# A two-layer perceiver: the first attention walked in pairs of tiles, and the expert gate and up products split in three

### What does this kernel compute?

```python
def reference(x, ctx_1024, ...):
    # H=16 query heads, 4 key heads, D=64; q and k are rms-normed; softmax over 1024 context rows
    x = x + _L0_xattn_ref(ctx_1024, _layernorm(x, axis=-1), ...)
    x = x + _L0_attn_ref(_layernorm(x, axis=-1), ...)      # decaying scan and a small MLP
    x = x + _L0_ffn_ref(_layernorm(x, axis=-1), ...)       # first mixture: 8 experts, top 2
    x = x + _L1_xattn_ref(_layernorm(x, axis=-1), ctx_1024, ctx_1024, ...)   # 16 heads of 16
    x = x + _L1_attn_ref(_layernorm(x, axis=-1), ...)
    x = x + _L1_ffn_ref(_layernorm(x, axis=-1), ...)
    return x

def _L0_xattn_ref(inputs, latent, wq, wk, wv, wo, q_norm_w, k_norm_w):
    ...
    scores = jnp.einsum('bkgqd,bksd->bkgqs', q, k)
    attn = jax.nn.softmax(scores.astype(jnp.float32), axis=-1).astype(q.dtype)
    out = jnp.einsum('bkgqs,bksd->bkgqd', attn, v)
    out = out.reshape(B, H, S_q, D).transpose(0, 2, 1, 3).reshape(B, S_q, H * D)
    return out @ wo.T

def _L1_ffn_ref(x, gate_w, gate_b, shared_wg, shared_wu, shared_wd, experts_wg, experts_wu, experts_wd):
    ...                                                    # 16 experts, top 2, and a shared one
    def _mlp(x, wg, wu, wd):
        return jnp.einsum('bsi,id->bsd', jax.nn.silu(x @ wg) * (x @ wu), wd)
    router_logits = jax.nn.sigmoid(x @ gate_w + gate_b)
    expert_values, expert_indices = jax.lax.top_k(router_logits, k=TOP_K)
    expert_values = expert_values / jnp.sum(expert_values, axis=-1, keepdims=True)
    hg = jnp.einsum('bsd,edi->bsei', x, experts_wg)
    hu = jnp.einsum('bsd,edi->bsei', x, experts_wu)
    all_outputs = jnp.einsum('bsei,eid->bsed', jax.nn.silu(hg) * hu, experts_wd)
    selected = jnp.take_along_axis(all_outputs, expert_indices[..., None], axis=2)
    expert_weighted = jnp.sum(expert_values[..., None] * selected, axis=2)
    return x + _mlp(x, shared_wg, shared_wu, shared_wd) + expert_weighted
```

### What was edited?

Three things change. In the first attention the last eight of the 16 tiles go in pairs: TensorE makes the scores of two tiles after one another, then turns one tile, multiplies two quarters of values, and turns the other; ScalarE and VectorE follow that order. In the second mixture the products of gate and up of experts 5 to 16 (twelve of 17) become three F32R products each of rounded parts, hi x hi, lo x hi and hi x lo. The parts of their weights are made by GpSimd during the second attention, the parts of zT by ScalarE and VectorE ahead of the experts. The wait for all of the weights' loads becomes a wait for each pair of experts.

```diff
--- before.py
+++ after.py
@@ -35,12 +35,14 @@
 G0 = H0 // HK0
 H1, D1 = 16, 16
 TILES = B * H0 // 2
+PAIRS_FROM = (4, TILES // 2)
 K1W = KT * 3 * 64
 KV1W = K1W + D
 FF = 512
 E0, F0 = 8, 128
 E1, F1 = 16, 128
 AHEAD = 3
+SPLIT_FROM = 5
 LN_EPS, RMS_EPS = 1e-5, 1e-6
 FAR = -1e30
 
...
@@ -196,6 +202,10 @@
         sm = new("sm", [P, 400])
         half = new("half", [P, 16])
         hid = place("hid", [P, AHEAD + 1, 2, P], F32, r_p)
+        wgu_lo = place("wgu_lo", [P, E1 + 1, KT, 2 * F1], F32R, r_ctx)
+        r_spare = r_ctx + 4 * ((E1 + 1) * KT * 2 * F1 + 4 * KT * D)
+        wgu_hi = [place(f"wgu_hi{n}", [P, KT, 2 * F1], F32R, (r_spare, r_wo0, r_q_hi)[n // 4] + n % 4 * 4 * KT * 2 * F1)
+                  for n in range(E1 + 1 - SPLIT_FROM)]
         assert top[0] <= nc.sbuf_usable_end, (top[0], nc.sbuf_usable_end)
 
         banks = [ctx.enter_context(nc.psum_tensor(f"bank{i}", [P, 512], F32)) for i in range(4)]
@@ -329,7 +339,7 @@
             for n in range(9):
                 sp.wait_ge(sem("score1"), n + 1)
                 es = slice(2 * n, min(2 * n + 2, E1 + 1))
-                load("wgu", wgu[:, es], t["wgu"][:, es])
+                load(f"wgu{n}", wgu[:, es], t["wgu"][:, es])
             sp.wait_ge(sem("score1"), TILES)
             load("wdn", wdn[:], t["wdn"])
             sp.wait_ge(sem("exp_sum"), E1 + 1)
@@ -422,7 +432,8 @@
                 split1(kT1_hi[:, ft, at:at + 512], kT1_lo[:, ft, S + at:S + at + 512],
                        kT1[:, ft, S + at:S + at + 512], "k_split1", n)
 
-            for g in range(3):
+            def scale_values(g):
+
                 b, hf = divmod(g, 2)
                 pool.wait_ge(sem("inv_all"), 4 + g + 1)
                 if g >= 1:
@@ -433,6 +444,23 @@
                                               ALU.add), "pv_biased1", g + 1)
                 pool.tensor_tensor(oT[:, hf, b, :], turned_v[:, 0:T], turned_v[:, T:2 * T],
                                    ALU.add).then_inc(sem("pv_read1"), 1)
+
+            def split_expert(n):
+
+                loaded(pool, f"wgu{(n + SPLIT_FROM) // 2}")
+                then(pool, pool.tensor_copy(wgu_hi[n][:], wgu[:, n + SPLIT_FROM]), "wgu_split", 2 * n + 1)
+                pool.tensor_tensor(wgu_lo[:, n + SPLIT_FROM], wgu[:, n + SPLIT_FROM], wgu_hi[n][:].bitcast(F32),
+                                   ALU.subtract).then_inc(sem("wgu_split"), 1)
+
+            for n in range(6):
+                split_expert(n)
+            scale_values(0)
+            for n in range(6, 10):
+                split_expert(n)
+            scale_values(1)
+            for n in range(10, E1 + 1 - SPLIT_FROM):
+                split_expert(n)
+            scale_values(2)
 
             for name in ROOTS[ROOTS.index("lnE"):]:
                 rsqrt(name)
@@ -658,19 +686,39 @@
                 if part == 3:
                     mm.then_inc(sem(f"pv{l}"), 1)
 
+            def values(l, n):
+
+                g, part = divmod(n, 4)
+                if part == 0:
+                    inv_spread(l, g)
+                pv(l, g, part)
+
             def attention(l):
-                for i in range(TILES + 6):
-                    if i < TILES and (l == 1 or i >= 2):
+
+                for i in range(2 * PAIRS_FROM[l]):
+                    if l == 1 or i >= 2:
                         score(l, i)
                     if l == 1 and i == 1:
                         v1_mm(14, 15)
-                    if 2 <= i < TILES + 2:
+                    if i >= 2:
                         p_turn(l, i - 2)
                     if i >= 6:
-                        g, part = divmod(i - 6, 4)
-                        if part == 0:
-                            inv_spread(l, g)
-                        pv(l, g, part)
+                        values(l, i - 6)
+                for p in range(PAIRS_FROM[l], TILES // 2):
+                    if p > PAIRS_FROM[l]:
+                        p_turn(l, 2 * p - 3)
+                    score(l, 2 * p)
+                    score(l, 2 * p + 1)
+                    p_turn(l, 2 * p - 2)
+                    values(l, 2 * p - 6)
+                    values(l, 2 * p - 5)
+                if PAIRS_FROM[l] < TILES // 2:
+                    p_turn(l, TILES - 3)
+                p_turn(l, TILES - 2)
+                values(l, TILES - 6)
+                p_turn(l, TILES - 1)
+                for n in range(TILES - 5, TILES):
+                    values(l, n)
 
             oT_flat = oT[:].rearrange("p k b t -> p (k b t)")[:, 0:D]
 
@@ -855,14 +903,25 @@
                    KT).then_inc(sem("gate_mm"), 1)
             for n in range(E1 + 1 + AHEAD):
                 if n <= E1:
-                    if n == 0:
-                        pe.wait_ge(sem("dma_wgu"), 9 * 16)
+                    if n < SPLIT_FROM:
+                        loaded(pe, f"wgu{n // 2}")
+                    else:
+                        pe.wait_ge(sem("wgu_split"), 2 * (n - SPLIT_FROM) + 2)
+                    if n == SPLIT_FROM:
+                        pe.wait_ge(sem("z_hi"), 1)
+                        pe.wait_ge(sem("z_lo"), 1)
                     if n > AHEAD:
                         pe.wait_ge(sem("exp_h"), n - AHEAD)
+                    parts = [(wgu[:, n], zT)]
+                    if n >= SPLIT_FROM:
+                        hi = wgu_hi[n - SPLIT_FROM]
+                        parts = [(hi, zT_hi), (wgu_lo[:, n], zT_hi), (hi, zT_lo)]
                     for gu in range(2):
-                        mm = linear(gu_bank(n)[:, gu * P:(gu + 1) * P],
-                                    lambda k: wgu[:, n, k, gu * F1:(gu + 1) * F1],
-                                    lambda k: zT[:, k, :], KT)
+                        for m, (w, z) in enumerate(parts):
+                            for k in range(KT):
+                                mm = pe.matmul(gu_bank(n)[:, gu * P:(gu + 1) * P], w[:, k, gu * F1:(gu + 1) * F1],
+                                               z[:, k, :], start=(m == 0 and k == 0),
+                                               stop=(m == len(parts) - 1 and k == KT - 1))
                     mm.then_inc(sem("exp_gu"), 1)
                 if n >= AHEAD:
                     m = n - AHEAD
@@ -955,17 +1014,25 @@
                 act.activation(inv_all[:, 0:n], inv_bank(g)[:, 0:n], ACT.Copy).then_inc(sem("inv_all"), 1)
 
             def attention(l):
-                for i in range(TILES + 4):
-                    if i >= 10 and i % 4 == 2:
+                pairs = 2 * PAIRS_FROM[l]
+                for i in range(pairs):
+                    if i in (10, 14):
                         inv_read(l, (i - 10) // 4)
-                    if i == TILES + 3:
-                        inv_read(l, 3)
-                    if 2 <= i < TILES + 2:
+                    if i >= 2:
                         pt_even(l, i - 2)
-                    if i < TILES:
-                        exp(l, i)
+                    exp(l, i)
                     if l == 1 and i < 2:
                         v1_copy(14 + i)
+                for i in range(pairs, TILES):
+                    if i in (10, 14):
+                        inv_read(l, (i - 10) // 4)
+                    if i > pairs:
+                        pt_even(l, i - 3)
+                    exp(l, i)
+                for i in range(TILES - (2 if pairs == TILES else 3), TILES):
+                    pt_even(l, i)
+                inv_read(l, 2)
+                inv_read(l, 3)
 
             loaded(act, "wkv0")
             act.activation(wkv_hi[0][:], wkv_raw[0][:], ACT.Copy).then_inc(sem("wkv_split0"), 1)
@@ -1057,6 +1124,8 @@
             act.wait_ge(sem("att_v"), 1)
             act.activation(att_v, banks[0][:, 0:D], ACT.Copy).then_inc(sem("att_v_sb"), 1)
 
+            act.wait_ge(sem("kept"), nth(KEPT, "lnF"))
+            act.activation(zT_hi[:], zT[:], ACT.Copy).then_inc(sem("z_hi"), 1)
             act.wait_ge(sem("g_logit"), 1)
             act.activation(s_("g_tanh", E1), s_("g_logit", E1), ACT.Tanh, scale=0.5).then_inc(sem("g_tanh"), 1)
             for n in range(E1 + 1):
@@ -1181,19 +1250,35 @@
                          "pv_read1", g + 1)
 
             def attention(l):
-                for i in range(TILES + 7):
-                    if i < TILES and (l == 1 or i >= 2):
+                for i in range(2 * PAIRS_FROM[l]):
+                    if l == 1 or i >= 2:
                         row_max(l, i)
                     if l == 1 and i == 1:
                         dve.tensor_tensor(x_bias[:], xs[:], row("bo1"), ALU.add).then_inc(sem("x_bias0"), 1)
-                    if i == TILES + 1:
-                        inv_sum(l, 3)
-                    if 2 <= i < TILES + 2:
+                    if i >= 2:
                         pt_odd(l, i - 2)
-                    if i >= 5 and i % 4 == 1 and i < TILES:
+                    if i in (5, 9, 13):
                         inv_sum(l, (i - 5) // 4)
-                    if i >= 10 and i % 4 == 2 and (l == 0 or i == TILES + 6):
```

(31 more changed lines are left out.)

### Where does the old version spend its time?

The page is one execution under the profiler, slowest core; times in us unless marked ns, Lnnn a source line. Parts: engine busy times, 40 slices in busy tenths (PEclk is TensorE's granted clock), DMA queues, the critical chain, the costliest instruction groups (busy, mean ns, idle before and its releaser), DMA issues.

```text
span 204.4 us, 4545 instructions
## 1 busy us (share of the span) xinstructions
PE 191.2 (94%) x1792; PEld 147.3 (72%) x1792; DVE 133.3 (65%) x285; ACT 110.9 (54%) x226; POOL 60.4 (30%) x77
## 2 busy tenths in 40 slices
PE   7799999988999999999999999899999987799993
PEld 6566878636666677889888896446777765699992
DVE  2456477679878784146345926898889443587774
ACT  2665766779677775034347266898888513022110
POOL 1238997799920000021010015960202210100000
PEclk9999999999999999999999999999999999999999
DMA  5999000000000000491000000699102800000000
GB/s 170 378 408 401 19 0 6 2 0 3 0 3 3 0 3 0 127 428 64 0 3 0 2 2 0 256 407 365 59 0 54 357 34 0 0 0 5 0 0 26
DMA packets 5045, 18.33 MB, mean 90 GB/s; under 512 B 921, under 2 KB 1825, under 8 KB 4257
## 3 DMA queue, kind: packets, MB, share of 16 engines
q1 hardware_dynamic: 5024, 18.05, 23.3%
HBM read 17.91 MB, written 0.13 MB: 88 GB/s over the span
## 4 chain that ended last, share of the span: by engine, by line
PE 75%; DVE 8%; issue 6%; ACT 5%; DMA 3%; SPq 0%; POOLq 0%; POOL 0%; DVEq 0%
PE bank L466 11%; PE bank L648 7%; PE wide L688 7%; PE bank L610 7%; PE wide L589 6%; PE wide L562 6%; PE bank L484 5%; PE bank L501 5%; PE bank L688 4%; DVE nmx L1137 4%; PE bank L655 4%; ACT prob L931 3%; DMA ctx_raw<-in_ctxT 3%; PE wide L775 2%; PE wide L723 2%
## 5 line engine op out<-in xcount | busy, mean ns | idle before, releaser
L1137 DVE TENSOR_REDUCE nmx<-wide 128x1 f32<-128x1024 f32 x32 | 39.1, 1223 | 11.1 <-PE wide L562 5.8
L931 ACT ACTIVATE prob<-wide,nmx 128x1024 f32<-128x1024 f32 x32 | 35.7, 1115 | 5.5 <-DVE nmx L1137 5.1
L610 PEld LDWEIGHTS bank<-consts,prob 64*128 64x128 f32 x480 | 18.8, 138 | 13.5 <-issue 10.2
L349 POOL TENSOR_TENSOR sm<-sm,half 128x1 f32<-128x1 f32 x8 | 4.4, 554 | 73.6 <-DVE sm L1084 68.1
L941 ACT ACTIVATE pt<-bank 128x512 f32<-128x512 f32 x30 | 17.9, 598 | 9.4 <-PE bank L610 9.1
L610 PE MATMUL bank<-consts,prob 64*128 64x64 f32 x480 | 20.6, 224 | 2.3 <-DVE pt L1164 1.0
L1164 DVE COPY pt<-bank 128x512 f32<-128x512 f32 x30 | 20.4, 681 | 0.8 <-PE bank L610 0.7
L357 POOL TENSOR_TENSOR krs<-kss,half 128x4 f32<-128x4 f32 x16 | 17.0, 1073 | 7.1 <-DVE kss L1120 7.1
L648 PE MATMUL bank<-pt,vals 128*64 128x256 f32 x128 | 16.5, 386 | 0.0
L466 PE MATMUL bank<-wkv_hi,ctx_hi 128*128 128x512 f32 x32 | 11.2, 430 | 1.4 <-ACT ctx_hi L975 1.4
L902 ACT ACTIVATE kT<-bank,cols 128x512 f32<-128x512 f32 x8 | 5.5, 688 | 12.5 <-PE bank L484 12.5
(11 more groups left out here) (236 smaller groups left out, 416.6 us busy)
## 6 DMA issues: line engine op xcount, KB each, us to landing
wgu<-in_wgu SPq DMA_DIRECT2D x8, 512.0 KB, 6.3
wdn<-in_wdn SPq DMA_DIRECT2D x1, 2176.0 KB, 8.9
w<-in_w SPq DMA_DIRECT2D x2, 1024.0 KB, 9.1
ctx_raw<-in_ctxT SPq DMA_DIRECT2D x3, 512.0 KB, 8.6
wq<-in_wq SPq DMA_DIRECT2D x1, 1024.0 KB, 7.8
wo<-in_wo SPq DMA_DIRECT2D x1, 1024.0 KB, 12.4
watt<-in_watt SPq DMA_DIRECT2D x1, 1024.0 KB, 4.6
wkv_raw<-in_wkv SPq DMA_DIRECT2D x1, 640.0 KB, 9.5
```

The costliest lines, as they stand in the source:

```text
L610: mm = pe.transpose(turned_bank(l, i, x)[:, kt * T:(kt + 1) * T], prob[at, i % 3, kt * P:(kt + 1) * P], ident[at, at])
L931: act.activation(prob[:, i % 3], scores(l, i)[:], ACT.Exp, bias=nmx[:, l, i:i + 1], accum_out=sums[:, l, i:i + 1]).then_inc(sem(f"exp{l}"), 1)
L1137: dve.tensor_reduce(nmx[:, l, i:i + 1], scores(l, i)[:], AX.X, ALU.max, negate=True).then_inc(sem(f"nmx{l}"), 1)
```

### How fast was the old version?

| engine | busy us | share of the span |
|---|---|---|
| TensorE matmul (PE) | 191.2 | 94% |
| TensorE weight load (PEld) | 147.3 | 72% |
| VectorE (DVE) | 133.3 | 65% |
| ScalarE (ACT) | 110.9 | 54% |
| GpSimd (POOL) | 60.4 | 30% |

### What was predicted before the run?

The prediction took TensorE to bound both places: 205.75 - 1.3 (pairs) + 5.4 (experts' products) + 0.1 (splits delaying GpSimd's scaling) = 209.95 us. It predicted 209.9 us, range 206.3 to 212.0.

### Did it help?

Run time went up by 3.1%.

The changed kernel takes 212.27 us (median of four runs, 211.33 to 213.62). Its time is 1.031 times that of the kernel before (95% interval 1.027 to 1.035), about 6.3 us more. That is slower, as forecast, but above the range of 206.3 to 212.0 us. The profiled execution took 211.33 us, with a span of 209.5 us against 204.4; the mean granted TensorE clock is 0.997 of 2.4 GHz, as good as before (0.998).

A forecast was written before the change was run, and what follows sets the result against it.

The forecast's parts named there:

- the three products make TensorE load more weights: Gate and up of twelve experts: twelve records at about 0.112 us, 1.34 us instead of 0.89, adding 5.4 us in all.
- the gate's four records: Experts' gate: 16 columns, yet 0.117 us per record, so the 128x128 weight load sets the pace, not the columns.
- what the splits on GpSimd cost beside the second attention: Second attention: splits of some 1.9 us each mostly fit beside it; slight delay of scaling of values, 0.1 us added.
- the pairs of the first attention: First attention: each pair saves two changes of matmul kind at 0.15 to 0.25 us; four pairs give back about 1.3 us.

### Why the direction was right and the time too low

**Main cause, forecast rightly: the three products make TensorE load more weights, and the loads are what these products cost.** Eight float32 records for gate and up of an expert became twelve rounded ones, each with a 128x128 weight load of its own. A record took 0.111 us before and takes 0.107 after, so the twelve take 1.29 us instead of 0.89; the product behind them grew from 0.43 to 0.48. Twelve experts at 0.45 us are 5.4 us, as forecast; from the gate to the last addition the kernel lost 5.31 us (29.32 against 24.01). That the figure fits so closely is in part luck: the forecast had 0.112 us for a record, which is 0.05 us too much for twelve, and nothing for the product behind them, which grew by as much; why it grew, no run shows. With the splits kept but float32 products put back, that stretch was 24.00 us again.

That the load sets the pace was read ahead of the result from the gate's four records, which have only 16 columns and yet come 0.117 us apart. Two runs showed it from both sides. With 64 of the 128 columns an expert still took 1.77 us. With as many columns in all but eight loads instead of twelve, it took 1.35. Records and loads were equal in number in both, but a record as such does not cost 0.107 us: the 16 records that turn a tile, also with 64 columns each, take 0.49 us in all; they go in turn to two halves of the rows, 0.061 us per record of a half, and their loads (64x128, for transposes) last 138 ns where the experts' last 192.

The Trainium skill, page "TensorE: Matmul & The Clock Gate", section "LDWEIGHTS (loading the stationary operand)", puts a load, in ns, at its number of columns divided by 1.2, whatever the contraction; for 128 columns that makes an estimate of 107 ns. This case's trace agrees for full 128x128 loads: 0.107 us per record. It agrees on the contraction as far as the load records go: those of 64x128 for the scores last 183 to 186 ns, those of 128x128 for the context and the experts 188 to 192.

**Failed: what the splits on GpSimd cost beside the second attention.** The prediction judged the splits by GpSimd's idle time, found that they mostly fit, and added 0.1 us for a slight delay of its scaling of values. This step failed and is the largest miss of the sum. The splits cost 1.3 us in the profiled execution of the changed kernel and 1.9 to 2.1 us in the four other kernels that keep them there. Twelve splits of 1.9 us are 23 us, and the first cannot begin before its weights have landed, for which GpSimd stood idle 1.8 to 2.0 us in those four kernels. GpSimd takes its work in the order in which the kernel gives it, and the last scaling of values, on which the output product waits, stands behind all of them. From the landing of the weights to the end of the last scaling in the kernel before there were 24.5 us; twelve splits and the three scalings took 26.7. GpSimd's idle time as a whole was enough, as there is more of it between the attention and the experts; the time ahead of the last scaling was not. The last scaling ended 80.5 to 81.3 us after the first attention's output product began, instead of 78.95, and the next layer norm followed 1.87 us behind it every time. With the scaling put ahead of the last two splits it ended at 79.6 us, TensorE no longer waited for it, and the stretch to the layer norm fell to 81.73 us, from 82.4 to 83.1, with 81.08 in the kernel before.

The 0.65 us that this run did not get back are another limit, which the late scaling had covered: VectorE and GpSimd met. VectorE's 128x128 operation on two SBUF operands took 1.30 us instead of 0.29, ending just behind a subtraction of GpSimd, and TensorE waited 0.6 us for it. In the changed kernel the same operation took up to 1.16 us, but there the scaling came later still, so this wait did not set the time. That GpSimd is the reason rests on the traces alone; a kernel without the meeting was not run. The Trainium skill, page "GPSIMD Engine Reference", section "8. Key points", says that GpSimd shares its SBUF interfaces with VectorE and that they get in each other's way when VectorE has two SBUF inputs. This case's traces agree: 1.16 and 1.30 us against 0.29.

**Mis-sized: the pairs of the first attention.** Forecast were 1.3 us, from two changes between kinds of matmul (scores, turning, values) saved per pair at 0.15 to 0.25 us each. The pairs alone gave 0.82 us there, and 0.81 to 0.83 in every run that had them. Values of a pair did fall by 0.14 us (1.88 against 2 x 1.01), and scores by 0.33 (1.45 against 2 x 0.89) in three of the four pairs; in the first the second tile's scores waited for ScalarE's exponential and nothing was saved. And one of the two turnings now comes behind values instead of scores and takes 0.64 to 0.71 us instead of 0.50, once with 0.09 us of idle time ahead of it. A saved change of kind at one place made a dearer one at another; the forecast had no term for that.

Together, by the stretches: 0.8 us gained, 1.9 to 2.1 and 5.3 lost, 6.4 to 6.6 us net, against 6.3 measured. The two mis-sized terms, both in the same direction, put the time just above the range.

### What carries over to other kernels?

Before splitting a float32 product into three rounded ones, ask whether the moving operand is long enough to hide the weight loads. Here the split paid on TensorE with 512 moving columns: where VectorE waited for the scores of a tile in the first attention, they took 1.15 us as float32 products and 0.98 as three times as many rounded ones. With 128 columns two records of one float32 product cost as much as two rounded ones, so three products cost nearly half as much again. If two of the three share their weights, load them once and let both parts of the moving operand pass as one record: eight records, half of them of 256 columns and half of 128, took 0.92 us here, against 1.29 for twelve of 128. And a helper engine with idle time is free only if nothing urgent stands behind the helper's work in its queue: look at who waits for the next item, not at the share of busy time.

### What did the runs show of the hardware?

- A full 128x128 weight load sets the pace of records with few columns, at the 2.4 GHz clock and for rounded and float32 blocks alike: 0.105 us per record with 64 rounded columns, 0.107 with 128; for float32 0.117 with 16 columns, 0.111 with 128.
- VectorE's operation on two SBUF operands, begun inside a GpSimd subtraction, ended 0.14 to 0.15 us behind it: 0.29 us became 1.16 and 1.30 us. GpSimd's subtraction kept its 1.27 us; a cast of GpSimd that began before VectorE's operation had ended took 0.67 us instead of 0.61. VectorE's copies from PSUM beside a subtraction kept their 0.68 us.
- The same turning of a tile's probabilities takes 0.49 us behind scores and 0.64 behind values.
